# Attention and expert feed-forward over 16 batches: straight-line program, gates ranked in two halves, gathers ahead into eight buffers, another order of steps

**Trace summary.** The page is one execution under the profiler, slowest core; times in us unless marked ns, Lnnn a source line. Parts: engine busy times, 40 slices in busy tenths (PEclk is TensorE's granted clock), DMA queues, the critical chain, the costliest instruction groups (busy, mean ns, idle before and its releaser), DMA issues. The chain is left out here.

```text
span 1293.8 us, 29459 instructions
## 1 busy us (share of the span) xinstructions
PE 1184.1 (92%) x8502; PEld 819.8 (63%) x8502; DVE 967.2 (75%) x3293; ACT 668.7 (52%) x1312; POOL 692.0 (53%) x1021
## 2 busy tenths in 40 slices
PE   6799999999999999999999998769999999999995
PEld 5545555555555555555555553348988888888885
DVE  3588888879889888888888879935666666666662
ACT  2357667667667677677667665522332323233320
POOL 1235344355355355345345443344888888888885
PEclk9779999999999999999999999979999999999998
DMA  5443443443443443443444342132555555556454
GB/s 141 114 116 83 116 116 100 116 116 98 115 115 98 115 115 99 115 115 100 113 115 112 100 99 67 34 114 38 111 99 95 114 93 102 94 100 109 85 78 53
DMA packets 106287, 130.31 MB, mean 101 GB/s; under 512 B 21580, under 2 KB 75476, under 8 KB 106196
## 3 DMA queue, kind: packets, MB, share of 16 engines
q1 hardware_dynamic: 76356, 94.46, 28.1%
q0 software_dynamic: 24576, 33.57, 15.6%
q10 hardware_dynamic: 5264, 1.32, 0.5%
HBM read 44.84 MB, written 33.55 MB: 61 GB/s over the span
## 5 line engine op out<-in xcount | busy, mean ns | idle before, releaser
L719 DVE CUSTOM_DVE_ANT_0 junk<-bank,rowmask 128x256 bf16<-128x256 f32 (+3 forms) x1024 | 454.9, 485 | 60.3 <-PE bank L866 38.0
L565 ACT ACTIVATE probs<-bank 128x512 f32<-128x512 f32 x640 | 377.3, 598 | 158.0 <-PE bank L887 143.8
L469 POOL TENSOR_SCALAR_AFFINE_SELECT probs<-probs 128x256 f32<-128x256 f32 (+1 forms) x640 | 224.2, 363 | 311.0 <-ACT probs L565 308.9
L866 PE MATMUL bank<-kstk,qstk 96*128 96x256 bf16 (+3 forms) x1024 | 250.7, 306 | 34.3 <-DVE rowmax L719 17.3
L887 PE MATMUL bank<-qstk,kstk 98*128 98x256 bf16 (+3 forms) x1024 | 251.0, 307 | 3.8 <-ACT probs L565 2.6
L1049 POOL DMA_INDIRECT out_rows<-mixed,rows x128 | 208.9, 1632 | 58.2 <-issue 38.1
L1078 ACT ACTIVATE hid<-bank 128x512 f32<-128x512 f32 x128 | 76.6, 598 | 228.5 <-PE bank L1141 228.5
L908 PE MATMUL bank<-probs,vaug 128*32 128x512 f32 (+3 forms) x2048 | 168.5, 448 | 6.6 <-POOL probs L469 6.6
L1157 PE MATMUL bank<-w_hi,hid_hi 128*128 128x256 f32 x512 | 147.3, 288 | 0.0
L1157 PE MATMUL bank<-w_hi,hid_lo 128*128 128x256 f32 x512 | 144.9, 283 | 0.0
L1157 PE MATMUL bank<-w_lo,hid_hi 128*128 128x256 f32 x512 | 144.8, 283 | 0.0
(11 more groups left out here) (131 smaller groups left out, 2097.8 us busy)
## 6 DMA issues: line engine op xcount, KB each, us to landing
qstk<-qk_part SPq DMA_DIRECT2D x96, 256.0 KB, 4.8
kstk<-qk_part SPq DMA_DIRECT2D x96, 256.0 KB, 4.7
xln<-in_L_attn_hidden_states SPq DMA_DIRECT2D x16, 512.0 KB, 6.1
xn_rows<-xn SPq DMA_DIRECT2D x16, 512.0 KB, 2.8
xres<-in_L_attn_hidden_states SPq DMA_DIRECT2D x16, 512.0 KB, 3.6
out_rows<-xres SPq DMA_DIRECT2D x16, 512.0 KB, 2.9
qstk<-in_L_ffn_w SPq DMA_DIRECT2D x8, 512.0 KB, 4.0
kstk<-in_L_ffn_w SPq DMA_DIRECT2D x8, 512.0 KB, 3.9
```

Source lines behind the costliest of these rows:

```text
L469: nc.gpsimd.affine_select(out=block, in_=block, compare_op=ALU.is_ge, fill=0.0, base=0, pattern=[[0, len(cols)], [1, P]], channel_multipli ...
L565: nc.scalar.activation(probs[n % 2][:, 512 * k:512 * k + 512], SCORET[k % 2][:], ACT.Exp, scale=SCALE).then_inc(exp_done, 1)
L719: last = nc.vector.tensor_tensor_reduce(out=junk[k % 2][:, col:col + width], in0=SCORE[score_bank(UN * n + k)][:, col:col + width], in1=ro ...
L866: last = nc.tensor.matmul(SCORE[score_bank(UN * n + k)][:, col:col + width], qstk[b % 2][0:KS, GH * g + h, P * i:P * i + P], kstk[b % 2][0 ...
```

**Old kernel.**

| what | value |
|---|---|
| median of 3 runs | 1296.34 us (1294.18 to 1297.32) |
| the profiled execution's own time | 1295.71 us |
| its span in the profile | 1293.8 us |
| mean granted TensorE clock | 0.969 |
| TensorE matmul busy | 1184.1 us (92%) |
| VectorE busy | 967.2 us (75%) |
| GpSimd busy | 692.0 us (53%) |
| ScalarE busy | 668.7 us (52%) |
| scatter-adds of the experts on GpSimd | 128, 1632 ns of one |
| instructions | 29459 |

**Task.**

```python
xn = layernorm(x)
# attention
q = einsum('bhtr,hrd->bhtd', einsum('btd,hdr->bhtr', xn, q_a), q_b)      # k in the same way
v = xn @ v_w.T + v_b
att = softmax(causal(einsum('bhtd,bhsd->bhts', q, k) / 4))
attn = (att @ v) @ o_w.T + o_b
# experts, capacity k = 512 * 2 // 8 = 128
probs = softmax(einsum('bsd,ed->bse', xn, choice_w))
G, I = top_k(swapaxes(probs, -1, -2), k)          # per batch and expert
x_in = xn[b, I]
h = silu(einsum('bekd,edf->bekf', x_in, w1))
x_mlp = einsum('bekf,efd->bekd', h, w2)
ffn = zeros_like(x).at[b, I].add(G[..., None] * x_mlp)
out = x + attn + ffn
```

**Patch.** Both loops are gone: every engine's program is written out. The gates are ranked in two halves of eight batches (64 rows each): the first half in slots 29 to 52, two operations a slot; of the second half 24 operations stand in slots 61 to 63 and 23 among the first six groups of the experts. The experts run first over batches 0 to 7, each expert in two groups, and then over batches 8 to 15, so that every expert's weights are loaded and split twice. The gathers of the first eight groups are issued in slots 55 to 61 and in the epilogue, into eight buffers made of tiles that attention no longer uses by then. `PROJECTIONS` and `SUMS` put the steps of a batch at other places, and the addition of the bias to the residual on GpSimd is a step of its own behind its load. The steps of the other engines in the experts' stage are those of before, without the loop.

```diff
+HB = B // 2
+HALF = HB * E
+PER_VISIT = HB // GB4
+VISITS = 2 * E
+PICKS = 8
...
 PROJECTIONS = (
-    [(0, "v", 1, 0), (1, "mid", 1, 3), (1, "yt", -1, 0), (2, "xload", 2, 0), (6, "yt", -1, 1), (8, "v", 1, 1),
-     (9, "lnstat", 2, 0), (9, "v", 1, 2)],
-    [(0, "v", 1, 3), (1, "lnstat", 2, 1), (2, "o", -1, 0), (5, "lnapply", 2, 0), (5, "o", -1, 1), (6, "o", -1, 2),
-     (8, "o", -1, 3)],
-    [(0, "xt", 2, 0), (1, "xres", 0, 0), (1, "xt", 2, 1), (6, "qk_first", 2, 0), (8, "qk", 2, 0),
-     (9, "qk_first", 2, 1)],
-    [(0, "qk", 2, 1), (0, "mid", 2, 0), (1, "mid", 2, 1), (4, "qk_first", 2, 2), (6, "qk", 2, 2), (8, "mid", 2, 2),
-     (8, "qk_first", 2, 3), (9, "qk", 2, 3)])
+    [(0, "xload", 2, 0), (0, "yt", -1, 0), (0, "mid", 1, 3), (4, "yt", -1, 1), (7, "lnstat", 2, 0), (8, "v", 1, 0), (9, "v", 1, 1), (9, "v", 1, 2), (9, "lnstat", 2, 1), (9, "o", -1, 0)],
+    [(4, "lnapply", 2, 0), (6, "v", 1, 3), (6, "o", -1, 1), (7, "o", -1, 2), (8, "o", -1, 3)],
+    [(0, "xt", 2, 0), (2, "xres", 0, 0), (2, "xt", 2, 1), (2, "xadd", 0, 0), (9, "qk_first", 2, 0), (9, "qk", 2, 0), (9, "qk_first", 2, 1)],
+    [(0, "qk", 2, 1), (0, "mid", 2, 0), (2, "mid", 2, 1), (8, "qk_first", 2, 2), (8, "qk", 2, 2), (9, "mid", 2, 2), (9, "qk_first", 2, 3), (9, "qk", 2, 3)])
 SUMS = (
-    [(2, "pv", 0, 0), (2, "pv", 0, 1), (3, "maxt", 2, 0), (4, "maxd", 2, 0), (5, "pv", 0, 2), (5, "pv", 0, 3), (7, "ytr", 0, 0)],
-    [(2, "pv", 0, 0), (2, "pv", 0, 1), (3, "maxt", 2, 0), (4, "maxd", 2, 0), (5, "pv", 0, 2), (5, "pv", 0, 3), (7, "ytr", 0, 0)],
-    [(2, "pv", 0, 0), (2, "pv", 0, 1), (3, "maxt", 2, 0), (4, "maxd", 2, 0), (5, "pv", 0, 2), (5, "pv", 0, 3), (7, "ytr", 0, 0)],
-    [(2, "pv", 0, 0), (2, "pv", 0, 1), (3, "maxt", 2, 0), (4, "maxd", 2, 0), (5, "pv", 0, 2), (5, "pv", 0, 3), (7, "ytr", 0, 0)])
+    [(2, "pv", 0, 0), (2, "pv", 0, 1), (2, "maxt", 2, 0), (5, "pv", 0, 2), (6, "pv", 0, 3), (7, "ytr", 0, 0), (7, "maxd", 2, 0)],
+    [(1, "pv", 0, 0), (3, "pv", 0, 1), (3, "maxt", 2, 0), (3, "maxd", 2, 0), (5, "pv", 0, 2), (5, "pv", 0, 3), (9, "ytr", 0, 0)],
+    [(1, "pv", 0, 0), (3, "pv", 0, 1), (3, "maxt", 2, 0), (4, "maxd", 2, 0), (5, "pv", 0, 2), (5, "pv", 0, 3), (7, "ytr", 0, 0)],
+    [(2, "pv", 0, 0), (3, "maxt", 2, 0), (3, "pv", 0, 1), (5, "pv", 0, 2), (5, "pv", 0, 3), (6, "maxd", 2, 0), (7, "ytr", 0, 0)])
...
-RANK_PLACES = {7: (4, 5, 6, 8, 9), 6: (0, 1, 3, 4, 6, 7), 5: (0, 1, 3, 4, 6, 7), 4: (0, 1, 3, 4, 6, 7),
-               3: range(8), 2: range(8), 1: range(8)}
+RANK_PLACES = (0, 6)
+RANK_FIRST = 29
+FETCH_PLACES = (0, 2, 4, 6)
+FETCH_FIRST = NG - PICKS - 1
+RANK_ENDS = {61: (1, 2, 3, 4, 6, 7, 8, 9), 62: (1, 2, 3, 4, 6, 7, 8, 9), 63: (1, 2, 3, 4, 6, 7, 8, 9)}
+RANK_LATE = 24
...
-    left = NG - G
-    if left == 8:
-        return [(5, ("gate_max", 0, 0)), (6, ("gate_max", 0, 1)), (7, ("gate_exp", 0, 0)), (8, ("gate_norm", 0, 0)),
-                (9, ("gate_norm", 0, 1))]
-    out = [(0, ("gate_norm", 0, 2)), (2, ("rankt", 0, 0)), (3, ("first_row", 0, 0))] if left == 7 else []
-    per_slot = RANK_PLACES
-    done = sum(len(places) for later, places in per_slot.items() if later > left)
-    if left in per_slot:
-        out += [(t, ("rank", done + m, 0)) for m, t in enumerate(per_slot[left])]
-        assert sum(map(len, per_slot.values())) == RANK_OPS
-    if left == 5:
+    out = []
+    for half, gates in enumerate((27, NG - 7)):
+        if G == gates:
+            out += [(5, ("gate_max", half, 0)), (6, ("gate_max", half, 1)), (7, ("gate_exp", half, 0)),
+                    (8, ("gate_norm", half, 0)), (9, ("gate_norm", half, 1))]
+        if G == gates + 1:
+            out += [(0, ("gate_norm", half, 2)), (2, ("rankt", half, 0))]
+    if G == 28:
+        out += [(3, ("first_row", 0, 0))]
+    done = len(RANK_PLACES) * (G - RANK_FIRST)
+    if 0 <= done < RANK_OPS:
+        out += [(t, ("rank", done + m, 0)) for m, t in enumerate(RANK_PLACES) if done + m < RANK_OPS]
+    if G == RANK_FIRST + RANK_OPS // len(RANK_PLACES) + 1:
+        out += [(1, ("rows", 0, 0))]
+    if G == RANK_FIRST + RANK_OPS // len(RANK_PLACES) + 2:
+        out += [(2, ("rowst", 0, 0))]
+    done = sum(len(places) for slot, places in RANK_ENDS.items() if slot < G)
+    if G in RANK_ENDS:
+        out += [(t, ("rank", done + m, 1)) for m, t in enumerate(RANK_ENDS[G])]
+        assert sum(map(len, RANK_ENDS.values())) == RANK_LATE
+    if NG - G == 5:
         out += [(0, ("w_load", 0, 0))]
-    if left == 1:
-        out += [(9, ("rows", 0, 0))]
+    if 0 <= G - FETCH_FIRST < PICKS - 1:
+        out += [(t, ("fetch", G - FETCH_FIRST, m)) for m, t in enumerate(FETCH_PLACES)]
     return out
...
-    return [("yt", B - 1, 0), ("rowst", 0, 0), ("gather", 0, 0), ("gather", 1, 0), ("yt", B - 1, 1)] \
+    return [("xadd", B - 1, 0), ("yt", B - 1, 0)] + [("fetch", PICKS - 1, j) for j in range(GB4)] \
+        + [("gather", 0, 0), ("gather", 1, 0), ("yt", B - 1, 1)] \
...
-            picked=[quarter(g % 2, 1 + g // 2).rearrange("p (j d) -> p j d", j=GB4) for g in range(EG)],
+            picked=[xn, xln] + [s.rearrange("p (j d) -> p j d", j=GB4) for s in
+                                [v[:].rearrange("p t f -> p (t f)").bitcast(fp32) for v in (xt_hi, xt_lo, *qk_part)]
+                                + [quarter(0, 1)]],
             w_in=[sem(f"w{w}_in") for w in (1, 2)],
             w_view=[w1.rearrange("e (t p) f -> e p t f", p=P), w2.rearrange("e (t p) d -> e p t d", p=P)],
             sel_done=sem("sel_done"),
-            gathered=[sem(f"gathered{g}") for g in range(EG)],
-            out_stored=sem("out_stored"))
+            gathered=[sem(f"gathered{g}") for g in range(PICKS)],
+            out_stored=sem("out_stored"),
+            ranked=[keep(f"ranked{u}", [HALF, T], fp32) for u in range(2)],
+            top=keep("top", [HALF, CAP], fp32), top_row=keep("top_row", [HALF, CAP], fp32),
+            top_at=keep("top_at", [HALF, CAP], u32), first=keep("first", [P, 1], fp32))
...
-                steps_fn(prologue_steps() + pair_steps(0), same)
-                with eng.Fori(1, PAIRS - 1) as i:
-                    steps_fn(pair_steps(1), lambda value, per_pair: i * per_pair + (value - per_pair))
-                steps_fn(pair_steps(PAIRS - 1) + epilogue_steps(), same)
+                steps_fn(every, lambda value, per_pair: value)
...
-                        if kind == "gather":
-                            if n == 0:
-                                pool.wait_ge(gate_step, GATED + RANK_OPS + 3)
-                                pool.wait_ge(xn_stored, 16 * B)
-                            gather(nc, moe, xn_dram, n)
+                        if kind == "fetch":
+                            if k == 0:
+                                if n == 0:
+                                    last = ("xt", B - 1, DT - 1)
+                                    pool.wait_ge(gate_step[0], GATED + RANK_OPS + 3)
+                                    pool.wait_ge(xn_stored, 16 * B)
+                                    pool.wait_ge(shared_ready[bank_of(last)], filled(last, at))
+                                elif n == 1:
+                                    pool.wait_ge(xn_done, B)
+                                elif n in (2, 3):
+                                    for last in (("v", B - 1, TT - 1), ("qk", B - 1, 3)):
+                                        pool.wait_ge(shared_ready[bank_of(last)], filled(last, at))
+                                elif n < PICKS - 1:
+                                    pool.wait_ge(stacked[(B - 1) % 2], STACK_DMAS * (B // 2))
+                                else:
+                                    pool.wait_ge(scoret_ready, UN * GB * (B - 1))
+                            gather(nc, moe, xn_dram, n, k)
...
-                        elif kind == "xres":
+                        elif kind == "xadd":
...
-def expert_steps(e):
+RANK_GROUPS = 6
+
+
+def expert_steps(body):
 
 
     out = []
     for grp in range(EG):
-        n = EG * e + grp
+        n = EG * body + grp
+        v, second = divmod(n, PER_VISIT)
+        if n == RANK_GROUPS:
+            out.append(("rowst", 1, 0))
         out += [("h", n, ft) for ft in range(FT)]
-        if grp == EG - 1 and e + 1 < E:
-            out += [("w", e + 1, 0), ("w_low", e + 1, 0)]
-        if n + 1 < E * EG:
+        if second and v + 1 < VISITS:
+            out += [("w", v + 1, 0), ("w_low", v + 1, 0)]
+        if n + 1 < EG * E:
             out += [("pick", n + 1, dt) for dt in range(DT)]
-        if n + 2 < E * EG:
-            out.append(("gather", n + 2, 0))
-        if n >= 1:
-            out += [("down", n - 1, j) for j in range(GB4 // 2)]
-        if grp == 0 and e >= 1:
-            out += [("w", e, 1), ("w_low", e, 1)]
-    return out + [("down", n, j) for j in range(GB4 // 2) if e == E - 1]
-
-
-def gather(nc, moe, xn_dram, n):
-
-    e, grp = divmod(n, EG)
-    for j in range(GB4):
-        nc.gpsimd.indirect_dma_start(
```

(181 more changed lines are left out.)

260 lines of the change are left out of this document (96 added, 164 removed).

**Forecast.** The prediction took TensorE as nearest to full in attention and GpSimd as the experts' bound, with TensorE to bound them after the change. Its terms: -17 - 4 - 5 + 7 - 7 = -26 us, giving 1270 us, range 1247 to 1292.

**Outcome.** Run time went down by 3.6%.

| kernel | median | range of runs | ratio to the kernel before |
|---|---|---|---|
| before | 1295.26 us (4 runs) | 1292.92 to 1297.32 | |
| changed | 1248.37 us (4 runs) | 1246.78 to 1248.68 | 0.9639 [0.9617, 0.9662] |

The change takes 46.9 us off, 3.6%; 26 us were forecast. The profiled execution of the changed kernel has a span of 1247.0 us and a mean granted clock of 0.975.

A forecast was written before the change was run, and what follows sets the result against it.

The forecast's parts named there:

- In the experts' stage GpSimd's 13.1 us a group bound, and with 32 gathers ahead TensorE would, at 12.2.: Experts' stage: 32 gathers issued earlier leave GpSimd 376 us and TensorE 390, against 419 before; TensorE becomes the bound.
- the 17 forecast: Experts' stage: gain counted as 17 us, out of a possible 29.
- The 419 us: Experts' stage before the change: GpSimd's time, at 13.1 us for each group of four batches.
- the 12 us taken off the 29: Experts' stage: possible gain of 29 us cut to 17 for the clock at the start and twice as many weight splits.
- GpSimd has room for the gathers in attention.: Ahead of the experts: GpSimd is under half busy, so 32 of the 128 gathers can be issued there.
- The handover gives 4 us.: Handover from attention to experts: TensorE, busy 12.1 us of 20, no longer waits for gathers; gain 4 us.
- Thinning the ranking in the last slots gives back 5 us.: Attention's last slots: only 24 ranking operations remain where six to eight per slot filled VectorE; gain 5 us.
- Two ranking operations a slot cost 7 us.: Earlier attention slots: two ranking operations per slot bring VectorE near full; cost 7 us.
- Loops gone, the addition apart and the new order give 7 us.: No loops, GpSimd's add moved behind the load it waits for, and the new order: together a gain of 7 us.
- It ends slower if VectorE becomes the bound.: VectorE: 47 more ranking operations and eight more weight-split pairs put 55 us on the path against 33 gained, 1318 us; slower 0.08.

**Why the prediction was right in its direction and half the size.**

**The main cause.** Of the 46.8 us between the two profiles, 23.4 lie in attention's slots, 5.3 in the handover and 18.1 in the experts. The largest part is attention, and it comes from two edits that give nothing alone. With both loops written out and nothing else the kernel took 1296.8 us, no difference to 1295.9; with the new order in the looped kernel it took 1300.7 us, 5 us slower; the changed kernel with the old order took 1290.5 us, against 1248.4 with the new one.

Each edit removes a stop that hides the other's. In the old order the load of x goes out behind the transfers that build the stack of k for TensorE's score products, and VectorE stands before the layer norm's statistics until the load lands (20.1 us of such waits before, 29.2 with only the loops gone, none in the changed kernel); the stack itself is late for TensorE (13.1, 23.7 and 5.3 us). In the loops VectorE stops once a pair of batches at the edge, 3.0 us with the old order and 4.7 with the new. The batches show how these meet:

- Before, from slot 24 to 52, a batch took 49.4 us with an edge and 46.2 to 46.3 without; the load was late by 2.0 to 2.1 us in the first kind and by 0.5 to 0.6 us in the second, behind the edge.
- With the loops gone and the old order, the load was late by some 2 us in every batch, and all took 47.5 to 48.6 us at the full clock.
- With the new order in the loops a batch took 45.1 us without an edge and 53.9 with one: TensorE waited 3.9 us, and behind the wait its granted clock was 0.50 for some 6 us.
- With both edits every batch from slot 4 to 24, ahead of the ranking, took 46.2 to 46.7 us at the full clock.

In the 16 slots from 8 to 24, where no kernel ranks, that made 196.5 us before, 191.2 and 199.1 with one edit alone, and 186.0 with both. The kernel before was slow there; against its steady pairs of 95.6 us the changed kernel's 92.9 to 93.2 are 2.7 us less, about the stop at an edge.

With the load, the statistics and the last middle part of k put back to their old places in the changed kernel, the waits for the load came to 44.8 us and the kernel took 1281.9 us, 33.6 us more. There, in the batch looked at, the load went out 3.3 us before VectorE reached the statistics, and VectorE waited 3.2 us for it; in the changed kernel it goes out 10.8 us before them. This shows that these places matter; it is no share of the 42 us between 1290.5 and 1248.4, as the waits are larger than the 25.6 us with the whole old order.

The second cause is the gathers issued ahead of the experts: with two groups ahead instead of eight the kernel took 1260.4 us, 12.0 us more.

The page "Runtime: NRT & Kernel Launch" of the Trainium skill, in "Instruction fetch mechanics", says that a taken branch outside the two pages at hand forces a fetch and stalls. The edges' stops with nothing to wait for, gone once the loops are, agree; that the fetch is their cause no run here shows.

The forecast was 26 us, and the profiles differ by 46.8. Of the 20.8 us between them 15.0 lie ahead of slot 55, 3.4 in the last slots, 1.3 in the handover and 1.1 in the experts. The measured 1248.4 us lies within the stated range, but only 1.4 us from its lower end: the width of the range covered a term that was mis-sized.

Point by point, with what the prediction said:

- *In the experts' stage GpSimd's 13.1 us a group bound, and with 32 gathers ahead TensorE would, at 12.2.* Right. The group went from 13.0 to 12.10 us and the chain from GpSimd to TensorE. The stage gave 18.1 us for the 17 forecast, but that closeness is in part luck. The 419 us that the prediction gave GpSimd before count all 128 gathers, though the kernel before also issued eight of them, from 848.38 to 858.3 us, ahead of TensorE's first transpose at 860.85. Without those it is 408 us, 18 above TensorE's 390 and not 29, and the 12 us taken off the 29 had no rows behind them. With gathers of two groups ahead instead of eight the stage took 438.1 us against 414.8, and the whole kernel 12.0 us more. Twice as many weight splits and the late ranking in the first six groups showed in one wait of 1.7 us on TensorE from 855 to 1220 us.
- *GpSimd has room for the gathers in attention.* Too kind: they cost about 8 us there. They stand between masks that TensorE waits for (3.4 us in one place; these waits account for less than 2 of the 8 us, and how the rest comes about stays open). The prediction had no term for them; the gain of the last slots covered it.
- *The handover gives 4 us.* 5.3.
- *Thinning the ranking in the last slots gives back 5 us.* The last eight slots gave 8.4 us although they hold those gathers, and with gathers of only two groups ahead the experts began another 7.9 us earlier. So thinning, together with the loops and the order in these slots, gave some 16 us (an estimate, 8.4 and 7.9), and the term was too small as well.
- *Two ranking operations a slot cost 7 us.* Right, for the new order. A pair of batches takes 92.9 us without and 95.0 to 95.5 us with its 16 operations, which makes 47 operations 6 to 8 us. With the old order the slots 24 to 55 took 388.7 us with ranking and 377.0 without: 12 us.
- *Loops gone, the addition apart and the new order give 7 us.* This is the step that failed. Up to slot 55 the change gave 15.0 us net of about 7 us of ranking, so the term measured 22 us. Of that 13.9 us lie ahead of slot 24, where the kernel before was at its slowest. The term was one lump with no row behind it; the prediction read TensorE as the nearest to full, 289.6 of 300 us. But its busy time is no fixed amount. These are three windows of one batch: of the kernel before with an edge, of the kernel before without one, and of the changed kernel (length, then busy us and matmuls of TensorE, weight loads, VectorE, ScalarE, GpSimd; clock, DMA share, GB/s):

```profile
234.30:283.90 49.60, 46.32 (x366) 27.24 (x365) 40.94 (x169) 33.40 (x68) 21.80 (x48) 1.00 0.45 115
```

```profile
283.94:330.40 46.46, 45.97 (x366) 27.11 (x365) 40.98 (x169) 33.15 (x68) 21.86 (x48) 1.00 0.41 106
```

```profile
228.10:274.60 46.50, 45.06 (x366) 26.91 (x364) 41.32 (x169) 33.03 (x68) 21.89 (x48) 1.00 0.46 114
```

  The first holds VectorE's stop of 2.8 us at 277.07 us and is 3.1 us longer than the changed kernel's; the second, without an edge, is as short as the changed kernel's, though the same 366 matmuls at the full clock count 0.9 us more as busy. The rows that carried the answer were in the kernel before: VectorE's 20.1 us of waits for a load and 15.2 us with nothing to wait for, on an engine that was busy 86% of the time.
- *It ends slower if VectorE becomes the bound.* It did not happen, though VectorE is at 289.4 of 300 us. The order had to take its waits away for the ranking to fit.

What stays open: which of the three kinds of step (load, statistics, middle part of k) carries most of the 33.6 us, as they were moved together; how the 42 us of the order divide among its steps; and whether the bias addition, apart from its load, counts, which was not tried alone. The changed kernel with the old projections and the new sums took 1326.0 us, more than the 1290.5 with both old, so the parts do not add. The new order without loops and without the ranking in halves was not run; it is read from 16 slots of the changed kernel. The 22 us are the 15.0 us up to slot 55 and the estimate of 7 us for the ranking there, and they hold the step of the bias addition too. With only attention's loop written out the kernel took 1300.9 us, 4.1 us more than with both; why the experts' loop would matter, no run shows.

**What to carry to other kernels.**

Where several engines run fixed programs at 85 to 95% of their time, a single edit may only move a stop to another place. Here two edits, one worth nothing and one costing 5 us alone, were worth some 22 us together, so try such edits in pairs before they are dropped. When two kernels are compared, compare the same kind of batch: here every second one held a loop's edge. And look at the granted clock behind a stop of TensorE, as it adds to what the stop costs (8.8 us for a batch with a stop of 4.7). Look at what an engine's idle time waits for, even when another engine bounds, and at how far ahead of its first use a load is issued: issued 3.3 us before its use, a load that takes 6 to 7 us to land stopped VectorE for 3.2 us; issued 10.8 us before, it did not. For work bound by the issue of indirect transfers, ask in which earlier stage the issuing engine has room: 24 gathers moved there cost 8 us and gave 23 us.

**What the runs showed of the hardware.**

- An edge of a loop stopped VectorE for 3.0 us, and for 4.7 to 4.8 us with another order of the same steps; in the straight programs those stops are gone (0.5 us in all), though the instruction queue moved 1.11 MB in place of 0.44.
- A stop of TensorE was followed by a stretch at its lower clock: with the new order in the loops it waited 3.9 us for VectorE at an edge, and the granted clock was 0.50 (1.2 GHz) from about 273 to 279 us, and again behind each further edge. In the changed kernel no 5 us from 85 to 775 us had a mean clock under 0.97.
- A ranking operation costs the same on 64 rows as on 128: 0.67 to 0.69 us for 512 elements.
- An indirect scatter-add of 128 rows took GpSimd 1.63 to 1.66 us and a gather 0.97 to 1.15 us, with 0.3 us before each, in all the kernels. A gather landed 2.8 us after its issue (the median in the kernel before), so that row is not the transfer. "Perfetto Trace Analysis" of the Trainium skill, in "DMA Instruction — SWDGE (GPSIMD)", says that the profiler's end of such an instruction is the end of writing its descriptors, not of the movement; these rows agree.
- TensorE's busy time is no measure of its room: 8508 matmuls counted 1163.0 us in the faster kernel and 8502 counted 1184.1 before. Part of that is the clock, whose granted mean is 0.975 against 0.969, but at clock 1.00 the 366 matmuls of a batch still counted 45.1 us against 46.0 in a batch of the kernel before without an edge and 46.3 in one with an edge.
